# A new order of all steps in an attention block kernel, and its first query and key weights on ScalarE's queue

### What is the reference?

```python
h = layernorm(x, ln1_g, ln1_b)                       # x: (2, 1024, 256) float32
x = attention(h, h, sa_wq, sa_wk, sa_wv, sa_wo, sa_bo) + x    # 16 heads of 64
h = layernorm(x, ln2_g, ln2_b)
x = attention(h, ctx, ca_wq, ca_wk, ca_wv, ca_wo, ca_bo) + x  # ctx: (2, 154, 192)
h = layernorm(x, ln3_g, ln3_b)
p = h @ ff_w1 + ff_b1                                # 256 -> 2048
a, gate = p[..., :1024], p[..., 1024:]
return a * gelu(gate) @ ff_w2 + ff_b2 + x
# attention: softmax(q @ k.T * 64**-0.5) @ v, then @ wo + bo, in float32
```

### Which lines change?

The list of steps is written anew from the first to the last line; the steps are the same but for their order, and the functions that carry them out are untouched. The order around the start and around the last two self-attention pairs (cut: the rest is changed in the same manner):

```diff
-    do(("root", 0), ("stats", 0))
+    do(("stats", 0))
     do(("ring", FIRST_RING))
-    do(("split", "qk", 0), ("split", "wv", 0), ("centre", 0), ("warm", 13, PV_BANK), ("stats", 1), ("warm", 6, PV_BANK), ("turn", 0, 0))
-    do(("turn", 0, 1), ("root", 1), ("h_low", 0), ("h_low", 1), ("centre", 1), ("Q_low", 0), ("K", 0, 0), ("Q", 0), ("turn", 1, 0), ("turn", 1, 1))
-    do(("fill",), ("V", 0, 0), ("move", 0), ("split", "qk", 1), ("h_low", 2), ("V", 0, 1), ("K", 0, 1), ("V", 0, 2), ("h_low", 3), ("K_low", 0, 0))
-    do(("move", 1), ("bias", 0), ("load", "qk", 4), ("K_low", 0, 1), ("table", "Exp"), ("X", 0, 0), ("X", 0, 2), ("split", "ctx"), ("X", 0, 1))
+    do(("centre", 0), ("load", "qk", 4), ("warm", 13, PV_BANK), ("root", 0), ("split", "qk", 0), ("turn", 0, 0), ("turn", 0, 1), ("split", "wv", 0))
+    do(("warm", 6, PV_BANK), ("h_low", 0), ("root", 1), ("move", 0), ("K", 0, 0), ("h_low", 1), ("Q", 0), ("stats", 1), ("centre", 1), ("V", 0, 0))
+    do(("K_low", 0, 0), ("turn", 1, 0), ("turn", 1, 1), ("h_low", 2), ("V", 0, 1), ("h_low", 3), ("V", 0, 2), ("V", 0, 3), ("V", 0, 4), ("Q_low", 0))
+    do(("load", "qk", 5), ("split", "qk", 1), ("split", "qk", 2), ("K", 0, 1), ("V", 0, 5), ("bias", 0), ("K_low", 0, 1), ("X", 0, 0), ("X", 0, 2))
...
-    do(("P", 5, 5), ("P", 5, 6), ("P", 5, 7), ("D", 5), ("S", 6, 0), ("X", 7, 1), ("S", 6, 1), ("S", 6, 2), ("recip", 5), ("normalise", 5))
-    do(("X", 7, 2), ("S", 6, 3), ("X", 7, 3), ("columns", 7), ("add", 6, 5), ("Y", 5), ("split", "ff", 0), ("P", 6, 0), ("P", 6, 1), ("P", 6, 2))
+    do(("P", 5, 1), ("P", 5, 2), ("S", 6, 0), ("S", 6, 1), ("X", 7, 2), ("P", 5, 3), ("P", 5, 4), ("P", 5, 5), ("P", 5, 6), ("move", 6), ("recip", 5))
+    do(("P", 5, 7), ("D", 5), ("normalise", 5), ("X", 7, 3), ("columns", 7), ("S", 6, 2), ("S", 6, 3), ("add", 6, 5), ("Y", 5), ("load", "w2"))
+    do(("P", 6, 0), ("P", 6, 1), ("P", 6, 2), ("P", 6, 3), ("add", 6, 6), ("P", 6, 4), ("add", 6, 7), ("P", 6, 5), ("load", "qk", 10), ("P", 6, 6))
...
-    do(("split", "o", 12), ("Y", 9), ("cross_X", 7), ("split", "o", 13), ("cross_S", 5), ("o_low", 11), ("recip", 12), ("normalise", 12), ("D", 12))
+    do(("cross_P", 3, 1), ("load", "o", 13), ("o_high", 11), ("split", "o", 12), ("cross_S", 5), ("recip", 11), ("Y", 9), ("load", "o", 14))
+    do(("load", "o", 15), ("Q", 15), ("D", 12), ("o_high", 12), ("normalise", 11), ("o_low", 11), ("cross_P", 4, 0), ("cross_P", 4, 1), ("recip", 12))
```

```diff
             for n in range(4):
                 sp.dma_start(x_all[:, 2 * n:2 * n + 2, :], io["x"][n]).then_inc(s_x[n], 16)
-                if n == 1:
-                    load("qk", 0)
             load("wv", 0)
...
         @block.scalar
         def _(act):
+            act.dma_start(qk_raw[:, 0, :], io["qk_self"][0]).then_inc(s_qk[0], 16)
             act.dma_start(vecs[:], io["vecs"]).then_inc(s_vec, 16)
             act.wait_ge(s_const, 1)
```

More of the change, by code:

```diff
@@ L83, in schedule @@
-    do(("move", 1), ("bias", 0), ("load", "qk", 4), ("K_low", 0, 1), ("table", "Exp"), ("X", 0, 0), ("X", 0, 2), ("split", "ctx"), ("X", 0, 1))
-    do(("split", "o", 0))
-    do(("ring", RING))
-    do(("X", 0, 3), ("columns", 0), ("load", "qk", 5), ("K_low", 1, 0), ("K_low", 1, 1), ("K", 1, 0), ("K", 1, 1), ("V", 0, 3), ("Q_low", 1))
-    do(("Q", 1), ("V", 0, 4), ("move", 2), ("split", "qk", 2), ("V", 0, 5), ("X", 1, 0), ("split", "wv", 1), ("S", 0, 0), ("K_low", 2, 0))
-    do(("S", 0, 1), ("S", 0, 2), ("S", 0, 3), ("X", 1, 1), ("K", 2, 0), ("V", 0, 6), ("V", 0, 7), ("V", 1, 0), ("X", 1, 2), ("load", "qk", 6))
@@ L89, in schedule @@
[L89 to L104, removed]
@@ L105, in schedule @@
-    do(("load", "ca_wv"), ("move", 6), ("Q_low", 7), ("S", 5, 2), ("S", 5, 3), ("X", 6, 3), ("columns", 6), ("K_low", 7, 0), ("split", "ca_wv", 0))
-    do(("add", 5, 6), ("split", "ca_wv", 1), ("Q", 7), ("add", 5, 7), ("K", 7, 0), ("Y", 4), ("load", "w2"), ("K", 7, 1), ("X", 7, 0), ("P", 5, 0))
-    do(("move", 7), ("load", "qk", 10), ("load", "o", 9), ("load", "o", 10), ("P", 5, 1), ("K_low", 7, 1), ("P", 5, 2), ("P", 5, 3), ("P", 5, 4))
-    do(("P", 5, 5), ("P", 5, 6), ("P", 5, 7), ("D", 5), ("S", 6, 0), ("X", 7, 1), ("S", 6, 1), ("S", 6, 2), ("recip", 5), ("normalise", 5))
@@ L109, in schedule @@
-    do(("X", 7, 2), ("S", 6, 3), ("X", 7, 3), ("columns", 7), ("add", 6, 5), ("Y", 5), ("split", "ff", 0), ("P", 6, 0), ("P", 6, 1), ("P", 6, 2))
-    do(("split", "qk", 10), ("add", 6, 6), ("P", 6, 3), ("P", 6, 4), ("add", 6, 7), ("recip", 6), ("P", 6, 5), ("P", 6, 6), ("normalise", 6))
-    do(("recip", 7), ("P", 6, 7), ("D", 6), ("S", 7, 0), ("load", "o", 11), ("normalise", 7), ("load", "qk", 11), ("load", "w1"), ("residual", 0))
-    do(("S", 7, 1), ("S", 7, 2), ("S", 7, 3), ("load", "qk", 12), ("load", "qk", 13), ("table", "Sqrt"), ("P", 7, 0), ("split", "qk", 11))
@@ L113, in schedule @@
[L113 to L116, removed]
@@ L117, in schedule @@
-    do(("move", 10), ("cross_X", 1), ("Q", 11), ("table", "Exp"), ("cross_V", 1, 1), ("Q_low", 11), ("cross_X", 2), ("cross_S", 0))
-    do(("load", "qk", 15), ("cross_S", 1), ("Q_low", 12), ("cross_X", 3), ("Q", 12), ("Q", 13))
-    do(("ring", CROSS_RING))
-    do(("move", 11), ("Q_low", 13), ("recip", 8), ("D", 8), ("normalise", 8), ("bias", 1), ("split", "qk", 14), ("cross_P", 0, 0), ("cross_P", 0, 1))
-    do(("move", 12), ("cross_X", 4), ("move", 13), ("cross_S", 2), ("Q", 14), ("D", 9), ("recip", 9), ("cross_P", 1, 0), ("cross_P", 1, 1), ("Y", 8))
@@ L122, in schedule @@
[L122 to L125, removed]
@@ L126, in schedule @@
-    do(("split", "o", 12), ("Y", 9), ("cross_X", 7), ("split", "o", 13), ("cross_S", 5), ("o_low", 11), ("recip", 12), ("normalise", 12), ("D", 12))
-    do(("recip", 13), ("load", "o", 15), ("o_high", 12), ("cross_P", 4, 0), ("cross_P", 4, 1), ("cross_S", 6), ("normalise", 13), ("o_low", 12))
-    do(("move", 15), ("recip", 14), ("o_low", 13), ("split", "ff", 4), ("Y", 10), ("normalise", 14), ("D", 13), ("cross_P", 5, 0), ("recip", 15))
-    do(("cross_P", 5, 1), ("D", 14), ("cross_S", 7), ("Y", 11), ("normalise", 15), ("Y", 12), ("residual", 1), ("cross_P", 6, 0), ("split", "ff", 5))
@@ L130, in schedule @@
-    do(("cross_P", 6, 1), ("D", 15), ("bias", 2), ("o_high", 13), ("cross_P", 7, 0), ("table", "Sqrt"), ("cross_P", 7, 1), ("root", 3), ("Y", 13))
-    do(("Y", 14), ("Y", 15), ("warm", 12, PV_BANK), ("table", "Gelu"), ("centre", 3), ("turn_own", 1), ("warm", 5, PV_BANK), ("gate", 0))
-    do(("hidden_high", 0), ("h_low", 5), ("linear", 0), ("linear", 1), ("linear", 2))
-    do(("ring", RING))
-    do(("gate", 1), ("gate", 2), ("hidden_low", 0), ("gate", 3), ("gate", 4), ("gate", 5), ("hidden_high", 1), ("hidden_low", 1), ("linear", 3))
@@ L135, in schedule @@
-    do(("hidden_low", 2), ("hidden_low", 3), ("linear", 4), ("hidden_low", 4), ("hidden_high", 2), ("linear", 5), ("hidden_high", 3))
-    do(("hidden_high", 4), ("linear", 6), ("down", 0), ("linear", 7), ("gate", 6), ("down", 1), ("store",), ("hidden_low", 5), ("hidden_low", 6))
-    do(("gate", 7), ("hidden_high", 5), ("hidden_low", 7), ("down", 2), ("down", 3), ("hidden_high", 6), ("hidden_high", 7), ("down", 4), ("down", 5))
-    do(("down", 6), ("down", 7), ("residual", 2))
+    do(("centre", 0), ("load", "qk", 4), ("warm", 13, PV_BANK), ("root", 0), ("split", "qk", 0), ("turn", 0, 0), ("turn", 0, 1), ("split", "wv", 0))
@@ new lines, in schedule @@
+    do(("warm", 6, PV_BANK), ("h_low", 0), ("root", 1), ("move", 0), ("K", 0, 0), ("h_low", 1), ("Q", 0), ("stats", 1), ("centre", 1), ("V", 0, 0))
+    do(("K_low", 0, 0), ("turn", 1, 0), ("turn", 1, 1), ("h_low", 2), ("V", 0, 1), ("h_low", 3), ("V", 0, 2), ("V", 0, 3), ("V", 0, 4), ("Q_low", 0))
+    do(("load", "qk", 5), ("split", "qk", 1), ("split", "qk", 2), ("K", 0, 1), ("V", 0, 5), ("bias", 0), ("K_low", 0, 1), ("X", 0, 0), ("X", 0, 2))
+    do(("table", "Exp"), ("fill",), ("X", 0, 1), ("X", 0, 3), ("columns", 0), ("K", 1, 0), ("K_low", 1, 0), ("K", 1, 1), ("move", 1), ("K_low", 1, 1))
@@ new lines, in schedule @@
+    do(("Q", 1), ("V", 0, 6), ("V", 0, 7), ("split", "wv", 1), ("Q_low", 1), ("X", 1, 0), ("X", 1, 1), ("split", "qk", 3), ("S", 0, 0), ("S", 0, 1))
+    do(("S", 0, 2))
+    do(("ring", RING))
+    do(("P", 0, 0), ("P", 0, 1), ("P", 0, 2), ("P", 0, 3), ("P", 0, 4), ("P", 0, 5), ("X", 1, 2), ("X", 1, 3), ("columns", 1), ("Q_low", 2))
+    do(("S", 0, 3), ("load", "qk", 6), ("split", "qk", 4), ("K_low", 2, 0), ("load", "qk", 7), ("K_low", 2, 1), ("K", 2, 0), ("V", 1, 0), ("K", 2, 1))
+    do(("Q", 2), ("recip", 0), ("V", 1, 1), ("P", 0, 6), ("move", 2), ("P", 0, 7), ("D", 0), ("S", 1, 0), ("S", 1, 1), ("S", 1, 2), ("S", 1, 3))
@@ new lines, in schedule @@
+    do(("split", "ctx"), ("X", 2, 0), ("K", 3, 0), ("V", 1, 2), ("V", 1, 3), ("P", 1, 0), ("split", "qk", 5), ("o_high", 0), ("P", 1, 1))
+    do(("normalise", 0), ("K_low", 3, 0), ("X", 2, 1), ("X", 2, 2), ("load", "qk", 8), ("recip", 1), ("o_low", 0), ("Q_low", 3), ("K_low", 3, 1))
```

(46 more changed lines are left out.)

### What did one profiled run look like?

The page is one execution under the profiler, slowest core; times in us unless marked ns, Lnnn a source line. Parts: engine busy times, 40 slices in busy tenths (PEclk is TensorE's granted clock), DMA queues, the critical chain, the costliest instruction groups (busy, mean ns, idle before and its releaser), DMA issues.

```text
span 244.9 us, 4621 instructions; the slowest of 8 cores (241.6 to 244.9 us)
## 1 busy us (share of the span) xinstructions
PE 224.2 (92%) x1724; PEld 173.5 (71%) x1724; DVE 153.6 (63%) x264; ACT 103.6 (42%) x202; POOL 114.7 (47%) x93
## 2 busy tenths in 40 slices
PE   7439999999999999999997996999999689989995
PEld 7438788677678767777683765786877456759995
DVE  3686772643784357694878786058548975877343
ACT  3135547236237306244160442807574613715521
POOL 1262237859545916939397692605057902422000
PEclk9958999999999999999999797999999958999999
DMA  4970000040012010161505012019410100100001
GB/s 137 312 259 1 3 0 0 3 86 4 0 6 83 23 24 0 45 151 22 131 0 174 0 16 53 0 37 316 123 25 1 22 3 22 24 0 0 0 4 43
DMA packets 11845, 13.17 MB, mean 54 GB/s; under 512 B 5520, under 2 KB 9328, under 8 KB 11376
## 3 DMA queue, kind: packets, MB, share of 16 engines
q1 hardware_dynamic: 11680, 12.87, 19.7%
q10 hardware_dynamic: 144, 0.01, 0.0%
HBM read 12.58 MB, written 0.26 MB: 52 GB/s over the span
## 4 chain that ended last, share of the span: by engine, by line
PE 62%; POOL 13%; issue 8%; DVE 7%; DMA 4%; ACT 4%; SPq 1%; DVEq 0%; POOLq 0%
PE psum L500 38%; POOL prob_sums L1232 11%; PE psum L616 6%; PE psum L633 6%; DMA wv<-in_sa_wv 4%; PE psum L592 3%; PE psum L601 3%; ACT probs L1101 2%; PE psum L748 2%; DVE prob_sums L943 2%; PE psum L731 2%; PE psum L783 2%; DVE recip L948 1%; DVE h_both L883 1%; POOL wv_lo L1211 1%
## 5 line engine op out<-in xcount | busy, mean ns | idle before, releaser
L1101 ACT ACTIVATE probs<-psum 128x512 f32<-128x512 f32 (+1 forms) x80 | 41.2, 612 | 41.0 <-PE psum L601 40.9
L1232 POOL TENSOR_TENSOR prob_sums<-prob_sums,probs 128x512 f32<-128x512 f32 x39 | 50.4, 1293 | 6.1 <-ACT probs L1101 0.7
L923 DVE TENSOR_REDUCE max_parts<-psum 128x1 f32<-128x512 f32 x64 | 40.2, 683 | 18.6 <-PE psum L592 18.6
L948 DVE RECIPROCAL recip<-psum 128x256 f32<-128x256 f32 x16 | 28.0, 1753 | 17.0 <-PE psum L500 17.0
L500 PE MATMUL psum<-h_both,pair_wqk_hi 128*128 128x512 f32 (+1 forms) x96 | 28.8, 387 | 7.0 <-DVE h_both L883 7.0
L1204 POOL TENSOR_TENSOR pair_wqk_lo<-pair_wqk,pair_wqk_hi 128x512 fp32r<-128x512 f32 (+1 forms) x12 | 14.8, 1239 | 39.6 <-DVE pair_wqk_hi L889 20.8
L616 PEld LDWEIGHTS psum<-queries,keys 64*128 64x128 f32 x384 | 29.1, 201 | 4.2 <-issue 1.1
L616 PE MATMUL psum<-queries,keys 64*128 64x256 f32 x384 | 31.0, 297 | 0.1
L633 PE MATMUL psum<-probs,values 128*64 128x256 f32 x256 | 30.2, 383 | 0.0
L1232 POOL TENSOR_TENSOR prob_sums<-probs 128x512 f32<-128x512 f32 (+1 forms) x12 | 15.4, 1285 | 30.4 <-ACT probs L1101 30.4
L500 PEld LDWEIGHTS psum<-h_both,pair_wqk_hi 128*128 128x128 f32 x96 | 17.5, 200 | 12.6 <-issue 8.3
(11 more groups left out here) (118 smaller groups left out, 420.0 us busy)
## 6 DMA issues: line engine op xcount, KB each, us to landing
pair_wqk<-in_qk_self SPq DMA_DIRECT2D x8, 256.0 KB, 5.7
w<-in_ff_w SPq DMA_DIRECT2D x1, 2048.0 KB, 11.5
probs<-in_x SPq DMA_DIRECT2D x4, 256.0 KB, 5.6
wv<-in_sa_wv SPq DMA_DIRECT2D x2, 512.0 KB, 9.0
pair_wo<-in_sa_wo SPq DMA_DIRECT2D x8, 128.0 KB, 7.0
pair_wqk<-in_q_cross SPq DMA_DIRECT2D x8, 128.0 KB, 2.4
pair_wo<-in_ca_wo SPq DMA_DIRECT2D x8, 128.0 KB, 2.4
w<-in_ff_w SPq DMA_DIRECT2D x1, 1024.0 KB, 5.5
```

The lines of the kernel that those rows point to most:

```text
L923: dve.tensor_reduce(m_part[:, J % 2, h, t, half:half + 1], psum[:, bank_of(item, h), :], AX.X, ALU.max).then_inc(s_x_read, 1)
L948: dve.reciprocal(recip[:, G % 2, :], psum[:, sums_bank(G), OWN:2 * OWN]).then_inc(s_recip, 1)
L1101: act.activation(probs[0:n, U % NPROBS, h].rearrange("p t q -> p (t q)"), psum[0:n, bank_of(item, h), :], ACT.Exp, scale=SCALE).then_inc(s ...
L1232: pool.tensor_tensor(total, first, prob(J, i)[0:n], ALU.add).then_inc(s_acc, 1)
```

### How fast was the old version?

| | before |
|---|---|
| time, median of 3 runs | 248.87 us (248.71 to 250.42) |
| profiled execution, its own time | 246.7 us |
| its span on the slowest core | 244.9 us (the 8 cores: 241.6 to 244.9) |
| TensorE busy | 224.2 us, 92% |
| TensorE weight loads | 173.5 us, 71% |
| VectorE busy | 153.6 us, 63% |
| GpSimd busy | 114.7 us, 47% |
| ScalarE busy | 103.6 us, 42% |
| mean granted TensorE clock of that core | 0.958 |
| chain that ended last, by engine | PE 62%, POOL 13%, issue 8%, DVE 7%, DMA 4%, ACT 4% |

### What did the forecast say?

The prediction took TensorE to bound the kernel. It summed 4.5 us at the start plus 3 us at later stops minus 1.5 us for new stops to 6 us, so 248.9 becomes 243.0 us, range 238.5 to 247.5.

### Did it help?

The edit saved 8.4% of the run time.

The kernel after takes 229.61 us (median of 4 runs, 228.92 to 229.75) against 249.64 us for the kernel before on the same chip: a ratio of 0.916, interval 0.905 to 0.927. The forecast was 243.0 us, 238.5 to 247.5. The profiled spans are 244.9 and 227.1 us, 17.8 us apart. TensorE's busy time fell by 6.6 us with the same 1,724 matmuls, and the rest of the 17.8 us is idle time.

What follows compares the result with a forecast made beforehand.

Steps and rivals of the forecast that it cites:

- TensorE bounds the kernel, so the gain lies at the start and at the three stops: Whole kernel: TensorE stops only three times over a microsecond after its first projection (1.83, 2.41, 3.42 us); no work is removed.
- The first projection moves from 16.00 us to 10.5 to 11.5 us, and 4.5 us are gained: Start: first projection at 10.5 to 11.5 us instead of 16.00, about 4.5 us gained and passed on by later steps.
- The two obstacles named: Start: VectorE's second-half statistics until 11.27 us, and ScalarE's wait for value weights until 11.82 us plus a 1.06 us copy.
- travel beside the first rows: Start: query and key weights load alongside the first rows; no cost was set for this.
- The value weights as the bound of the next step: Step after the first projection: value weights' low part, ready at 15.31 us, still bounds it, perhaps half a microsecond sooner.
- The stop at the denominators of pair 5 is covered by scores steps, that of pair 6 shrinks by half, 3 us with the clock: Later stops: two pair 6 scores steps cover 1.83 us, the 2.41 us stop halves; 3 us gained including clock.
- the 0.65 us taken as the full-clock value: Denominators: four matmuls take 1.04 against 0.65 us, cited as the clock falling after a stop.
- The third stop is VectorE's, 11.90 us busy in 15, and is left: Third stop, 3.42 us: put down to VectorE, 11.90 us busy in 15, and left with no gain counted.
- 1.5 us of new stops: Whole kernel: 1.5 us set against the gain for new stops that a relaid order makes.
- A slower kernel by a worse order of VectorE in cross attention: Cross attention: worse-ordered reciprocals and maxima make two or three 3.4 us stops, 252 us; slower by over 1%: chance 0.10.

### Why was the prediction wrong?

**The main cause of the gain.** In the kernel before, VectorE and GpSimd met: three times in the second half of the kernel a VectorE operation with both inputs in SBUF started while GpSimd was computing from SBUF, and it stood until GpSimd was done. TensorE's next step hung on that operation or on the one behind it in VectorE's order. A sum of 0.69 us took 2.83 and 2.84 us, and a low part of 0.42 us took 4.22 us. TensorE stopped for 1.83, 2.41 and 3.42 us, and the granted clock fell to its lower level (1.2 of 2.4 GHz) for part of the microseconds behind each stop: over stretches of 4 us it was 0.62, 0.66 and 0.51 of the full one. The new order puts these operations at times when GpSimd does something else: its cross-attention value splits, for instance, start at 116.44 and 120.37 us, ahead of VectorE's sums of that pair at 129.85. With the old order of TensorE and only three GpSimd splits made later and one low part given from VectorE to GpSimd, the kernel took 234.93 us instead of 249.11. That is 14.2 of the 20.0 us that the whole change brought. The reverse shows it too: two pairs of idle GpSimd subtractions in the new kernel made it 233.37 us, and memsets of the same length, which read nothing, left it at 229.71 against 229.61.

The Trainium skill, page "SBUF — State Buffer", section "Who interferes with whom", states that a VectorE instruction with two SBUF inputs contends with a GpSimd instruction that reads SBUF, and not with one that only writes it. The traces agree on both halves: 5.39 us for three sums beside the subtractions, 2.15 beside the memsets. The same section says of the port pair that the two engines share that "it's an exclusive lock". Beside the subtractions the trace agrees: the first sum took 2.37 us and the second 2.26, one subtraction each, and the second subtraction took 2.34 us against 1.89 for the first. The low part of 4.22 us got no such turn: it stood through the end of one GpSimd operation and through three more. Why the turns were given so differently stays open.

Point by point:

- *TensorE bounds the kernel, so the gain lies at the start and at the three stops.* Right. Both kernels run the same 1,724 matmuls, and of the 17.8 us between the profiled spans 11.2 are idle time of TensorE and 6.6 busy time (mean granted clock 0.958 before, 0.985 after).
- *The first projection moves from 16.00 us to 10.5 to 11.5 us, and 4.5 us are gained.* Wrong. It started at 15.85 us on the slowest core (14.6 against 14.9 in the median). The two obstacles named, VectorE's second statistics and ScalarE's wait for the value weights, did go. But that the weights "travel beside the first rows" was taken as free, with no term in the sum: in the new order the statistics of the first rows end at 7.7 us in the median with the new load and at 6.0 with the old one, and with the weights there earlier their GpSimd split met the normalisation of those rows (2.41 us instead of 1.38). With the old load in the new order the first projection comes at 11.7 us in the median, at 10.6 to 10.9 on the four cores without that meeting, and the kernel takes 226.80 us; with the new load in the old order it takes 251.72 instead of 249.13. The second half of the change costs about 3 us. The list of what delays the low part of the rows in the old order missed one thing as well: VectorE made it beside GpSimd's split of the value weights, and its first operation took 2.42 us, the second 0.68. The value weights as the bound of the next step were read rightly: with the old load TensorE waits 0.74 us for them on the slowest core.
- *The stop at the denominators of pair 5 is covered by scores steps, that of pair 6 shrinks by half, 3 us with the clock.* The direction was right, cause and size were wrong. Both stops went entirely, and they went just as well in the old order of TensorE once GpSimd's splits were moved: of 4.2 us 0.3 was left, and the time fell by 4.9 us. Filler was not what was missing. The 3 us also held no term for the clock, as 1.83 and half of 2.41 make 3.0 already, and the 0.65 us taken as the full-clock value stood itself right behind a stop, where the clock fell only later: it was 0.96 from 132 to 136 us and 0.62 in the next 4 us.
- *The third stop is VectorE's, 11.90 us busy in 15, and is left.* This is the step that cost most. The 11.90 us were read as work, but 3.80 of them were one 0.42 us operation standing still. With the low part given to GpSimd beside the moved splits, the kernel went from 244.19 to 234.93 us. These 9.3 us, the stop and the low clock behind it, are the largest single term, and the prediction set it at zero.
- *1.5 us of new stops.* None came: on the slowest core the longest wait of TensorE behind the start is 0.2 us.
- *A slower kernel by a worse order of VectorE in cross attention.* It did not happen: from 190 to 205 us VectorE is as busy (11.53 us), and TensorE never stops for more than 0.2 us there.

What is left, 8.1 us between the 234.93 us (old order, collisions gone) and the 226.80 us (new order, old load), holds the 3.2 us by which the first projection starts earlier (14.9 against 11.7 us, median). The rest is spread over short waits and was not taken apart. Part of it is smaller meetings of the same kind: in the first of these kernels VectorE's six low parts take 1.08 us in the median and up to 2.38, and in the second 0.42 and up to 0.75.

### What carries over to other kernels?

Before calling an engine short of time, compare the single durations of equal operations: a sum that takes 0.69 us in one place and 2.83 in another is waiting, not working, and the busy share hides it. Where VectorE has an operation with two SBUF inputs on the critical path, keep GpSimd's reading work out of that moment, or give the operation itself to GpSimd in its turn; an order that does so was worth more here than filler for TensorE. A transfer moved to a second queue can still delay those of the first, and data that arrive earlier also start the work on them earlier, which can then meet something else: put in front only what the first step needs.

### What did the runs show of the hardware that was not expected?

- Between GpSimd operations that follow each other at once a held VectorE operation sometimes gets its turn and sometimes not. Between the two added subtractions it did (2.37 us for a sum of 0.69, and the second subtraction waited), and in the kernel before at 71.49 us (1.19 us for a low part of 0.42 beside two splits). At 192.37 us it did not: 0.42 us became 4.22 through the rest of one operation and three whole ones.
- Not only operations with two tensor inputs are held. At the start of the kernel after one of the four normalising operations, which read one tile and two numbers per row, took 1.44 us instead of about 0.4, from 10.17 to 11.61 us, while GpSimd's split ran from 10.19 to 11.45. This is read from coincidence in the traces; no run isolates it.
- A stop of 3.42 us had very different prices. In the profile of before the clock was back by 205 us on every core; with three GpSimd splits of the old order made later, behind the same stop, one core was granted 0.60 from 190 to 205 us and 0.72 in the next 15 us, although TensorE was busy all the time from 195 to 210 us, and it ended at 245.8 us where another core of the same execution ended at 235.8. Three windows of before show the fall behind the stop:

```profile
192.00:196.00 4.00, 1.56 (x20) 1.07 (x19) 4.00 (x2) 2.02 (x6) 4.00 (x4) 1.00 0.16 33
196.00:200.00 4.00, 3.02 (x13) 1.54 (x14) 3.92 (x7) 0.42 (x1) 0.30 (x1) 0.64 0.02 4
200.00:204.00 4.00, 4.00 (x27) 3.14 (x27) 1.85 (x5) 1.32 (x4) 1.60 (x2) 0.51 0.14 33
```

- 256 KB on ScalarE's queue, beside 1 MB of rows on SyncE's, delayed the statistics of the first half of the rows by 2.3 us in the old order (5.5 to 7.8 us, median) and by 1.7 in the new one (6.0 to 7.7), although on the old queue the same bytes left right behind that half.
